# The causal mask of the maxima's diagonal blocks, added by TensorE in all eight batches

**Profile.** One profiled execution on the slowest core, in us unless ns is written; L12 is line 12 of the kernel. 1 busy time (PEld: TensorE's weight loads), 2 busy tenths in 40 slices (PEclk: granted clock), 3 DMA queues, 4 the chain that ended last, 5 costly groups with the idle time before them and its releaser, 6 DMA issues.

```text
span 2049.6 us, 36362 instructions
## 1 busy us (share of the span) xinstructions
PE 1897.2 (93%) x12320; PEld 927.4 (45%) x12320; DVE 1424.7 (70%) x4350; ACT 854.3 (42%) x996; POOL 371.0 (18%) x366
## 2 busy tenths in 40 slices
PE   5699999998999989999899989999899999999898
PEld 3243555335553445435454344543445435553444
DVE  4785598755987559874798557976589765987244
ACT  1356422662236622465225642256331663226621
POOL 4211220231211211112211122011220221201100
PEclk9599999999999999999999999999999999999999
DMA  5620521205302143023232040320503205302000
GB/s 156 118 32 2 93 61 34 43 17 78 83 12 43 40 56 83 23 32 67 44 72 49 2 87 23 79 43 3 94 32 62 44 2 92 63 12 43 2 0 21
DMA packets 69824, 99.53 MB, mean 49 GB/s; under 512 B 13328, under 2 KB 32528, under 8 KB 69648
## 3 DMA queue, kind: packets, MB, share of 16 engines
q1 hardware_dynamic: 69648, 97.16, 24.6%
HBM read 62.79 MB, written 33.55 MB: 47 GB/s over the span
## 4 chain that ended last, share of the span: by engine, by line
PE 72%; issue 9%; DVE 8%; DMA 4%; ACT 3%; SPq 2%; POOL 1%; DVEq 0%; POOLq 0%; ACTq 0%
PE psum L475 17%; PE psum L524 11%; PE psum L571 11%; PE psum L546 9%; PE psum L464 5%; PE psum L429 5%; PE psum L491 5%; PE psum L382 3%; DMA k_st<-scratch 3%; ACT region L759 2%; PE psum L673 2%; PE psum L406 2%; DVE mx L1022 2%; SPq L325 2%; DVE mx L1018 2%
## 5 line engine op out<-in xcount | busy, mean ns | idle before, releaser
L759 ACT ACTIVATE region<-psum 128x1024 f32<-128x1024 f32 x576 | 560.8, 1024 | 337.7 <-PE psum L546 335.1
L1022 DVE TENSOR_REDUCE mx<-psum 128x1 f32<-128x512 f32 (+2 forms) x1120 | 578.9, 526 | 138.5 <-PE psum L524 127.6
L475 PE MATMUL psum<-region,w 128*128 128x512 f16 x2048 | 519.8, 378 | 0.0
L524 PE MATMUL psum<-k_st,q_st 96*128 96x512 bf16 (+3 forms) x1536 | 449.7, 338 | 58.1 <-DMA k_st<-scratch 33.7
L752 ACT ACTIVATE region<-psum 128x512 f16<-128x512 f32 x256 | 153.1, 598 | 557.0 <-PE psum L475 445.2
L546 PE MATMUL psum<-q_st,k_st 99*128 99x512 bf16 (+3 forms) x1536 | 321.9, 329 | 16.3 <-DMA q_st<-m_parts 8.2
L571 PE MATMUL psum<-region,v_all 128*32 128x256 f32 (+3 forms) x4096 | 335.2, 419 | 0.0
L864 POOL TENSOR_SCALAR_AFFINE_SELECT region<-region 128x512 f32<-128x512 f32 x256 | 168.4, 677 | 831.5 <-ACT region L759 831.5
L524 PEld LDWEIGHTS psum<-k_st,q_st 96*128 96x128 bf16 x1536 | 138.3, 98 | 344.6 <-issue 74.2
L475 PEld LDWEIGHTS psum<-region,w 128*128 128x128 f16 x2048 | 195.1, 97 | 213.4
L1026 DVE CUSTOM_DVE_ANT_0 dump<-psum,tri_sb 128x128 bf16<-128x128 f32 x896 | 235.5, 281 | 0.0
(11 more groups left out here) (80 smaller groups left out, 1330.0 us busy)
## 6 DMA issues: line engine op xcount, KB each, us to landing
scratch<-parts SPq DMA_DIRECT2D x32, 768.0 KB, 4.0
q_st<-scratch SPq DMA_DIRECT2D x192, 128.0 KB, 5.3
k_st<-scratch SPq DMA_DIRECT2D x192, 128.0 KB, 7.6
x_in<-in_x SPq DMA_DIRECT2D x8, 1024.0 KB, 9.9
out<-y SPq DMA_DIRECT2D x16, 512.0 KB, 3.0
q_st<-m_parts SPq DMA_DIRECT2D x96, 8.0 KB, 1.9
region<-in_k SPq DMA_DIRECT2D x1, 1024.0 KB, 10.0
cos_sb<-in_cos SPq DMA_DIRECT2D x1, 512.0 KB, 5.5
```

Of the source, the lines that this page charges most:

```text
L475: mm = pe.matmul(psum[:, q, :], w1[:, c, o * P:(o + 1) * P], a[:, c, :], start=(c == 0 and i == 0), stop=(c == 7 and i == 1), skip_group_c ...
L524: mm = pe.matmul(psum[:, mx_bank(b, e), col:col + end - a], q_st[0:KR, buf, j, t * P:(t + 1) * P], k_st[0:KR, buf, j, a:end], start=True, ...
L759: act.activation(probs[:, U % RING, 2 * h:2 * h + 2, :], psum[:, 2 * h:2 * h + 2, :], ACT.Exp, scale=SCALE).then_inc(exp_done, 1)
L1022: op = dve.tensor_reduce(mx[:, g % 2, j, t, a // BANK:a // BANK + 1], psum[:, bank, col:col + wide], AX.X, ALU.max)
```

**Starting point.**

| what | value |
|---|---|
| median of 3 launches | 2052.6 us (2050.03 to 2058.72) |
| profiled execution: its own span | 2049.6 us |
| TensorE matmul busy | 1897.2 us, 93% |
| TensorE weight load busy | 927.4 us, 45% |
| VectorE busy | 1424.7 us, 70% |
| ScalarE busy | 854.3 us, 42% |
| chain that ended last | PE 72%, issue 9%, DVE 8%, DMA 4%, ACT 3% |
| stretch 540 to 780 us, TensorE and VectorE busy | 224.96 and 170.05 us of 240 |
| granted TensorE clock in that stretch | 0.97 |

**Computes.**

```python
q = _rope(q, THETA); k = _rope(k, THETA)
scores = jnp.einsum('hbqd,hbkd->hbqk', q, k) * scale
scores = jnp.where(causal, scores, -jnp.inf)
attn = jax.nn.softmax(scores, axis=-1)
o = jnp.einsum('hbqk,hbkd->hbqd', attn, v)
x = _layernorm(x + attention(x))
x = _layernorm(x + ffn(x))        # 256 -> 1024 -> 1024 -> 256
```

**Change tried.**

`masked` no longer asks for batch 0, so TensorE adds the mask to each diagonal block in all batches. VectorE reads each piece with one plain maximum, the form that batch 0 had; the masked maximum over 128 by 128 and its output buffer go.

```diff
-        dump = sb("dump", [P, 4, P], BF16)
...
                     for t, a, end, col in MX_UNITS[u]:
-                        masked = first(b) and end == (t + 1) * P
+                        masked = end == (t + 1) * P
                         mm = pe.matmul(psum[:, mx_bank(b, e), col:col + end - a],
                                        q_st[0:KR, buf, j, t * P:(t + 1) * P], k_st[0:KR, buf, j, a:end],
                                        start=True, stop=not masked, skip_group_check=True)
...
                     for t, a, end, col in MX_UNITS[u]:
-                        diag = end == (t + 1) * P
-                        wide = end - a - (P if diag else 0)
-                        if first(b):
-                            place = a // BANK if wide else 2
-                            op = dve.tensor_reduce(mx[:, g % 2, j, t, place:place + 1],
-                                                   psum[:, bank, col:col + end - a], AX.X, ALU.max)
-                            continue
-                        if wide:
-                            op = dve.tensor_reduce(mx[:, g % 2, j, t, a // BANK:a // BANK + 1],
-                                                   psum[:, bank, col:col + wide], AX.X, ALU.max)
-                        if diag:
-                            dumps[0] += 1
-                            op = dve.tensor_tensor_reduce(dump[:, dumps[0] % 4, :],
-                                                          psum[:, bank, col + wide:col + wide + P],
-                                                          tri_sb[:, :], 1.0, LOWEST, ALU.add, ALU.max,
-                                                          mx[:, g % 2, j, t, 2:3])
+                        wide = end - a > P or end != (t + 1) * P
+                        place = a // BANK if wide else 2
+                        op = dve.tensor_reduce(mx[:, g % 2, j, t, place:place + 1],
+                                               psum[:, bank, col:col + end - a], AX.X, ALU.max)
```

More of the change, by code:

```diff
@@ L905, in _ @@
         def _(dve):
-            dumps = [0]
             SWAP = [i ^ 1 for i in range(32)]
```

**Estimate beforehand.** The prediction took TensorE to bound the kernel where the change acts. 2052.6 us before, plus 54 us of mask matmuls, less 25 us of waits given back, summed to 2082 us; it predicted 2080 us, range 2048 to 2106.

**Effect.** Run time went up by 1.7%.

The changed kernel takes 2089.4 us (median of 4 launches, 2084.95 to 2090.44) against 2051.3 us before (4 launches, 2048.98 to 2058.72): a ratio of 1.0166, 95% interval 1.0142 to 1.0189. It is slower by 1.7%. The span of its profiled execution is 2088.7 us.

What follows compares the result with a forecast made beforehand.

Steps and rivals of the forecast that it cites:

- TensorE bounds the kernel where the change acts: Whole kernel: TensorE is busy for 93% of the span and makes 72% of the chain of waits, VectorE 8%.
- A mask matmul moves the next start by 0.06 us and its weight load stays hidden: On TensorE: each added matmul of 128 columns delays the next start by 0.06 us, as seen in batch 0.
- 896 of them are 54 us, most of it on the path: TensorE, seven batches: 896 x 0.06 = 54 us added, mostly between MLP or attention matmuls that are ready.
- VectorE loses about 156 us net: VectorE, seven batches: 309.5 us of masked maxima go, 153 us of plain maxima work come back.
- TensorE gets most of 27 us of waits back, 25 us: TensorE's weight loads waiting for maxima: 27 us truly lost, of which shorter VectorE work gives back 25 us.
- The 0.1 us per wait: TensorE's 269 idle pieces before weight loads, mean 0.45 us: 0.1 us each truly lost, as earlier matmuls still stream.
- The way to the other side: Nearly all 121.6 us idle lost, half of 54 us hidden in waits: about 2020 us; faster by over 0.5% had 0.12.

**Why the prediction was right, and which term was off.**

The prediction was 2080 us, between 2048 and 2106, slower with 0.70; the kernel took 2089.4 us, 38 us over its predecessor where 27 to 29 were forecast. The main cause is the one that it named: 896 matmuls of 128 columns more on TensorE, the engine that bounds the kernel. With VectorE's part left as it was, adding these matmuls alone made the kernel 43 us slower (ratio 1.0226); with VectorE's part shortened and the matmuls left out it was level with the kernel before (ratio 0.9986, 0.9961 to 1.0011). In what follows, sums over the attention stages are corrected for time at the lower clock level, an estimate that leaves some 3 us of uncertainty in a difference.

- **TensorE bounds the kernel where the change acts.** Right. It has 72% of the chain of waits before and 78% after, and in the MLP stage of the changed kernel it is busy for 105.80 of 105.80 us.
- **A mask matmul moves the next start by 0.06 us and its weight load stays hidden.** Right. It is 58 ns in the changed kernel; with 64 columns instead of 128 it became 32 ns with the same weight load.
- **896 of them are 54 us, most of it on the path.** Slightly too high. Two comparisons, with VectorE's long and short form, give 43 and 45 us. In the MLP stages a batch pays 3.3 to 3.5 us for 69 matmuls, 4.0 by 58 ns each; in attention 20 us are paid in seven batches, 24 by 59 ns each. Some of the new matmuls stand where TensorE waited before: beyond the 215 ns that a second-layer matmul of 512 columns takes, TensorE lost 1.17 us in each MLP stage of the kernel before, in five places, and 0.51 us in three once the mask matmuls were added and nothing else was changed. 4.0 less 0.66 us is the 3.3 us that were measured.
- **VectorE loses about 156 us net.** This step failed: it was about 49 us. Its busy time, which counts overlapping records once, fell by 38.9 us. The sum multiplied counts by recorded means, 281 and 83 ns for a masked maximum and its accumulator read, and these records overlap with the next instruction. The starts below show what the engine really takes.
- **TensorE gets most of 27 us of waits back, 25 us.** This is the term that was mis-sized. The shorter form of VectorE gave back 6 us: 4.0 us in seven MLP stages and 2.3 us in attention, without the matmuls; 4 us with them. With every maximum cut to 32 columns, in the changed kernel, another 16 us came back by the traces. So with the mask in place some 20 us was the most that shorter maxima were seen to give, and the change took only 0.07 of 0.67 us off most of them, as the starts below show. The 0.1 us per wait that the prediction took as truly lost was not the fault: in an MLP stage of the kernel before it was 1.17 us in 8 or 9 waits of 3.5 to 3.7 us in all.

One of these waits in an MLP stage of the kernel before, in the timeline of TensorE (start us, us, engine, line; in brackets the idle time before it and what ended it):

```profile
778.39 0.59 PE L475 MATMUL psum<-region,w 128*128 128x512 f16 x2
...
779.32 0.10 PEld L524 LDWEIGHTS psum<-k_st,q_st 96*128 96x128 bf16 x1 [0.83 <-DVE mx L1026]
779.32 0.39 PE L524 MATMUL psum<-k_st,q_st 96*128 96x512 bf16 x1 [0.34 <-DVE mx L1026]
```

Matmuls of this form start 215 ns apart where nothing holds them up, so a next one could have started at 778.82, and it starts at 779.32: 0.50 us are lost, where the weight load is listed as idle for 0.83. At the same place of the changed kernel it is less than 0.1 us of 0.41:

```profile
789.99 0.59 PE L474 MATMUL psum<-region,w 128*128 128x512 f16 x2
790.50 0.10 PEld L523 LDWEIGHTS psum<-k_st,q_st 96*128 96x128 bf16 x1 [0.41 <-DVE mx L1014]
```

VectorE in an MLP stage of the kernel before, its timeline:

```profile
589.94 0.55 DVE L1022 TENSOR_REDUCE mx<-psum 128x1 f32<-128x384 f32 x1
590.40 0.28 DVE L1026 CUSTOM_DVE_ANT_0 dump<-psum,tri_sb 128x128 bf16<-128x128 f32 x1
590.61 0.08 DVE L1026 DVE_READ_ACCUMULATOR2_ANT mx<- 128x1 f32 x1
...
591.08 0.28 DVE L1026 CUSTOM_DVE_ANT_0 dump<-psum,tri_sb 128x128 bf16<-128x128 f32 x1
591.28 0.08 DVE L1026 DVE_READ_ACCUMULATOR2_ANT mx<- 128x1 f32 x1
591.28 0.29 DVE L1026 CUSTOM_DVE_ANT_0 dump<-psum,tri_sb 128x128 bf16<-128x128 f32 x1
```

And in an MLP stage of the changed kernel:

```profile
1033.04 0.68 DVE L1014 TENSOR_REDUCE mx<-psum 128x1 f32<-128x512 f32 x1
1033.63 1.22 DVE L917 TENSOR_TENSOR rope_buf<-psum,cos_sb 128x1024 f32<-128x1024 f32 x1
```

A masked maximum starts, 0.20 to 0.21 us later its accumulator is read, and the next masked maximum starts at the very time of that read (591.28). The read costs nothing and the maximum 206 ns (median of 896), not 281 + 83. A maximum over 384 columns gives way after 0.46 us, so 384 columns and a masked block are 0.67 us, and one plain maximum over 512 is 0.59 to 0.60 us (1033.04 to 1033.63): 0.07 us less. For a block that stands alone it is 206 against 198 ns (medians). 672 x 0.07 + 224 x 0.008 us = 49 us, near the 38.9 us of the busy times and a third of 156. The Trainium skill ("Perfetto Trace Analysis", Optimizing Scalar/DVE Operations) says that an instruction's recorded duration holds a part that overlaps with the next instruction; the 281 ns record that gives way after 206 agrees.

The two errors point in opposite directions, 10 us too much cost and 19 us too much relief, and together they are about the 9 us by which the sum came out short (54 - 25 = 29 us forecast, 38 measured). So it is in part luck that the forecast came as near as it did. The way to the other side that the prediction gave, nearly all 121.6 us of idle weight loads being lost time, fell; its sum of 2020 us took back 60 us of them, half and not nearly all, without a reason. With maxima of 32 columns weight loads still stood idle for 98.9 us behind them, and the kernel gained 16 us by the traces. Such a row says which event came last before a weight load, and in the MLP stages, where it can be read from the starts, the matmuls before it were still streaming for two thirds of that time (1.17 us lost of 3.5 to 3.7).

**What to carry to other kernels.**

Before moving work from a half-busy engine to the one that bounds, price what leaves by the distance between starts in the timeline, not by recorded durations: here 364 ns of records were 206 ns of engine. A matmul added to a bound TensorE costs its columns even if its weight load is hidden (58 ns for 128 columns, 32 ns for 64), less what of it falls into a wait that was there before. Idle time of weight loads is no measure of what a faster partner gives back (121.6 us idle, 6 us gained). Compare the stages that repeat exactly, as the MLP stages here to 0.02 us, when whole launches scatter by some us.

**What the runs showed of the hardware beyond that.**

Much of the scatter of the launches goes with the granted clock. Over the 50 launches of the experiments, each group of launches of one kernel taken against its own mean, a granted clock lower by 0.001 goes with about 2 us more, and with that taken off the scatter falls from 4.2 to 2.2 us. In the changed kernel, toward the end of an attention stage:

```profile
1237.00:1247.90 10.90, 7.34 (x36) 6.10 (x33) 7.53 (x29) 1.13 (x2) 1.01 (x1) 1.00 1.09 144
1247.90:1258.10 10.20, 5.53 (x7) 2.44 (x8) 3.21 (x7) 0.00 (x0) 2.85 (x2) 0.52 0.52 72
```

In the 10.9 us before the fall TensorE was busy for 7.34 us; in the next 10.2 us it was granted about half its clock, the level of 1.2 GHz. Such stretches come in nearly every attention stage of every kernel here, with 0 to 15 us a stage, and not at the same places in each pass: in the first trace of the changed kernel an attention stage with 6.8 us at the lower level took 144.8 us and the one before it, with 13.7 us, 149.0 us. So one pass can differ from the next by as much as the change moved it, 2.4 us, and more. The seven MLP stages that are compared here, at full clock throughout, have none of it.
